# Row-sum inverses through 32x32 transposes, and the diagonal and first sums at other places in the order

## What was changed

The second half of `EO1`, which the rope doesn't use after the start, becomes `TS`. `inverse_sums` transposes the 512 columns of `SUM` in blocks of 32x32 into `TS`, inverts one column of each of the 16 blocks in place, and transposes back a view that repeats each of these columns 32 times. `normalise` is cut in two (`split_context` is its second part), with `add_out` between them or behind, depending on the place. VectorE's `diagonal_sums` are issued before and between the parts of the rope, and GpSimd's `first_chunk_sums` are issued in two parts, the first ahead of the mask of unit 2.

```diff
+        RS, TS = EO[1][:, 0, :], EO[1][:, 1, :]
...
-            def first_chunk_sums(n, p):
+            def first_chunk_sums(n, p, part):
...
-                wait_apart(pool, mask_done, masked_count(n, u + 2), pool_passed)
+                wait_apart(pool, mask_done, masked_count(n, u + 1 + part), pool_passed)
+                if part == 0:
...
+                    pool.tensor_copy(sum0[:, :, 0:P], by_head(u, 0, P)).then_inc(pool_summed, 1)
+                    summed_add(None, done, sum0[:, :, P:CH], by_head(u, P, CH), by_head(u + 1, 0, CH - P))
                 else:
...
+                    summed_add(2, done, sum0[:, :, 3 * P:CH], sum0[:, :, 3 * P:CH], by_head(u + 1, 3 * P, CH))
+                    summed_add(3, done, sum0[:, :, 2 * P:CH], sum0[:, :, 2 * P:CH],
+                               PR[:, (u + 2) % NP, 0:CH].rearrange("p (h s) -> p h s", h=2))
...
-                        if v == 2:
-                            first_chunk_sums(n, p)
+                        if v in (1, 2):
+                            first_chunk_sums(n, p, v - 1)
...
             def inverse_sums(m):
...
-                dve.reciprocal(RS, SUM).then_inc(sums_read, 1)
+                squares = TS.rearrange("p (s j) -> p s j", j=32)
+                dve.transpose(TS, SUM).then_inc(sums_read, 1)
+                dve.wait_ge(sums_read, m + 1)
+                own.add(dve.reciprocal(squares[:, :, 0], squares[:, :, 0]))
+                own.wait()
+                own.add(dve.transpose(RS.rearrange("p (s j) -> p s j", j=32), squares[:, :, 0:1].broadcast_to([P, CH // 32, 32])))
...
                         if before:
                             inverse_sums(m - 1)
+                            normalise(m - 1, 1)
                             add_out(m - 2, b if p == 1 else 1 - b, 0)
-                            normalise(m - 1, 1)
+                            split_context(m - 1, 1)
...
                         inverse_sums(m)
...
+                        else:
+                            normalise(m, 0)
+                            if before:
+                                add_out(m - 1, b if p == 1 else 1 - b, 1)
+                        split_context(m, 0)
...
+                        diagonal_sums(n, p, 0)
                         if more and p == 0:
                             rope_products(i, 0, [(rope_done, i)])
+                        diagonal_sums(n, p, 1)
+                        if more and p == 0:
                             rope_parts(i, 0, ...
-                        diagonal_sums(n, p, 0)
+                        diagonal_sums(n, p, 2)
                         if more and p == 0:
                             rope_products(i + 1, 1, [(rope_done, i + 1)])
-                        diagonal_sums(n, p, 1)
-                        diagonal_sums(n, p, 2)
-                        if more and p == 0:
                             rope_parts(i + 1, 1)
```

More of the change, by code:

```diff
@@ L163, in build @@
         EO.append(sb(att, "EO1", [P, 2, CH]))
-        RS = EO[1][:, 0, :]
+        RS, TS = EO[1][:, 0, :], EO[1][:, 1, :]
         WOr = sb(att, "WOr", [P, 2, D])
@@ L1039, in summed_add @@
                 pool.tensor_tensor(out, a, b, ALU.add).then_inc(pool_summed, 1)
-            def first_chunk_sums(n, p):
+            def first_chunk_sums(n, p, part):
                 u, m, done = PU * p, 4 * n + 2 * p, POOL_SUMS * (2 * n + p)
-                wait_apart(pool, mask_done, masked_count(n, u + 2), pool_passed)
-                if not isinstance(m, int) or m >= 2:
-                    wait_apart(pool, sums_done, m - 1, pool_passed)
-                else:
[L1047 to L1052, removed]
+                wait_apart(pool, mask_done, masked_count(n, u + 1 + part), pool_passed)
+                if part == 0:
+                    if not isinstance(m, int) or m >= 2:
+                        wait_apart(pool, sums_done, m - 1, pool_passed)
+                    else:
+                        pool.wait_ge(v_stored[1], 16)
+                    pool.tensor_copy(sum0[:, :, 0:P], by_head(u, 0, P)).then_inc(pool_summed, 1)
+                    summed_add(None, done, sum0[:, :, P:CH], by_head(u, P, CH), by_head(u + 1, 0, CH - P))
+                else:
+                    summed_add(2, done, sum0[:, :, 3 * P:CH], sum0[:, :, 3 * P:CH], by_head(u + 1, 3 * P, CH))
+                    summed_add(3, done, sum0[:, :, 2 * P:CH], sum0[:, :, 2 * P:CH],
+                               PR[:, (u + 2) % NP, 0:CH].rearrange("p (h s) -> p h s", h=2))
             def full_sums(n, u):
@@ L1222, in inverse_sums @@
                     own.wait()
-                dve.reciprocal(RS, SUM).then_inc(sums_read, 1)
+                squares = TS.rearrange("p (s j) -> p s j", j=32)
[4 more added lines that the diff above has]
+                own.add(dve.transpose(RS.rearrange("p (s j) -> p s j", j=32), squares[:, :, 0:1].broadcast_to([P, CH // 32, 32])))
             def normalise(m, c):
-                dve.wait_ge(sums_read, m + 1)
+                own.wait()
                 dve.wait_ge(ctx_read, m + 1)
@@ L1230, in normalise, with split_context @@
                 own.add(dve.tensor_tensor(cx, cx, RS, ALU.mult))
+            def split_context(m, c):
                 own.wait()
@@ L1233, in normalise @@
                     dve.wait_ge(y_done, m)
-                src = cx.rearrange("p (t s) -> p t s", t=TPC)
+                src = CX[:, c, :].rearrange("p (t s) -> p t s", t=TPC)
                 own.add(dve.tensor_copy(CTh[:], src))
@@ L1375, in body @@
                         inverse_sums(m)
[L1376 to L1383, removed]
+                        if early:
+                            if before:
+                                add_out(m - 1, b if p == 1 else 1 - b, 1)
+                            if p == 0:
+                                attention_stats(0)
+                            else:
+                                for half in range(2):
+                                    new_x_norm(0, half)
+                            normalise(m, 0)
+                        else:
+                            normalise(m, 0)
+                            if before:
+                                add_out(m - 1, b if p == 1 else 1 - b, 1)
+                        split_context(m, 0)
                         if early and p == 0:
@@ L1404, in body @@
                             router_read(0, SD[:, 0, :])
-            steps = B * (2 * 4 + 4 * 2)
+            steps = B * (2 * 4 + 4 * 4)
             body(0, first=True)
@@ L1417, in _ @@
             normalise(M - 1, 1)
+            split_context(M - 1, 1)
             add_out(M - 2, 1, 0)
```

## The computation

```python
q = rope((h @ Wq) as 32 heads of 64);  k, v = 8 groups, each used by 4 heads;  k = rope(k)
scores = 30 * tanh((q @ k.T + alibi) / 8 / 30), causal
probs = softmax(scores, axis=-1)          # exp, divided by the row sum
ctx = probs @ v
x = x + layernorm(ctx @ Wo + bo)          # then the experts: x + layernorm(moe(layernorm(x)))
```

## Where the time went without the edit

| | before |
|---|---|
| median of 3 runs | 1341.61 us (1340.22 to 1343.06) |
| the profiled execution, its own time | 1343.3 us |
| its span in the profile | 1341.6 us |
| granted TensorE clock, mean | 0.982 of full speed |
| busy: TensorE matmul / VectorE / ScalarE / GpSimd | 1257.7 / 1031.1 / 771.3 / 644.8 us |

### One profiled run, no edit

One profiled execution on the slowest core, in us unless ns is written; L12 is line 12 of the kernel. 1 busy time (PEld: TensorE's weight loads), 2 busy tenths in 40 slices (PEclk: granted clock), 3 DMA queues, 4 the chain that ended last, 5 costly groups with the idle time before them and its releaser, 6 DMA issues.

```text
span 1341.6 us, 20495 instructions
## 1 busy us (share of the span) xinstructions
PE 1257.7 (94%) x6448; PEld 819.6 (61%) x6448; DVE 1031.1 (77%) x1250; ACT 771.3 (57%) x976; POOL 644.8 (48%) x550
## 2 busy tenths in 40 slices
PE   5979999999999999999999999999877899999997
PEld 4745555555555555555555555554445788888886
DVE  7739797887978889788897888978988865455455
ACT  4465666767667676676756757666753544242333
POOL 2446555757657685575766668565551420000000
PEclk9989999999999999999999999999888999999998
DMA  4683341514315143251432505225111210000000
GB/s 159 232 269 88 87 93 42 135 35 99 85 48 133 29 104 78 55 133 22 112 72 61 133 16 118 65 62 118 41 55 36 83 36 17 0 0 16 0 16 16
DMA packets 56517, 100.67 MB, mean 75 GB/s; under 512 B 25449, under 2 KB 31977, under 8 KB 56073
## 3 DMA queue, kind: packets, MB, share of 16 engines
q1 hardware_dynamic: 56475, 100.14, 29.3%
HBM read 34.89 MB, written 14.81 MB: 37 GB/s over the span
## 4 chain that ended last, share of the span: by engine, by line
PE 70%; DVE 18%; issue 6%; SPq 2%; DMA 1%; ACT 1%; DVEq 0%; POOL 0%; ACTq 0%
PE PS L456 24%; PE PS L587 17%; PE PS L568 10%; PE PS L569 8%; PE PS L715 6%; PE PS L604 4%; DVE ts L1171 3%; DVE EO L1170 2%; DVE EO L1223 1%; DVE sum L1254 1%; DVE stats L1124 1%; SPq L365 1%; DVE EO L1178 1%; DVE yacc L1281 1%; DVE ST L1186 1%
## 5 line engine op out<-in xcount | busy, mean ns | idle before, releaser
L870 ACT ACTIVATE PR<-PS 128x1024 f32<-128x1024 f32 (+1 forms) x320 | 300.1, 938 | 240.6 <-PE PS L569 104.7
L587 PE MATMUL PS<-PR,VS 128*64 128x512 f32 (+3 forms) x1536 | 322.1, 512 | 1.7 <-ACT CX L884 1.7
L890 ACT ACTIVATE PR<-PR 128x1024 f32<-128x1024 f32 (+1 forms) x320 | 311.0, 972 | 0.0
L568 PE MATMUL PS<-QSa,KKa 128*128 128x512 f32 (+3 forms) x768 | 284.2, 378 | 8.4 <-ACT PR L870 6.9
L1223 DVE RECIPROCAL EO<-PS 128x512 f32<-128x512 f32 x64 | 214.5, 3351 | 90.7 <-PE PS L604 70.7
L1030 POOL TENSOR_SCALAR_AFFINE_SELECT PR<-PR 128x256 f32<-128x256 f32 x256 | 157.3, 636 | 258.5 <-ACT PR L890 258.5
L569 PE MATMUL PS<-QSb,KKb 68*128 68x512 f32 (+3 forms) x768 | 256.7, 350 | 0.0
L568 PEld LDWEIGHTS PS<-QSa,KKa 128*128 128x128 f32 x768 | 147.2, 192 | 166.3 <-ACT PR L870 92.3
L456 PE MATMUL PS<-XTh,WF 128*128 (+1 forms) x528 | 178.9, 400 | 2.1 <-DVE yacc L1434 1.8
L1039 POOL TENSOR_TENSOR sumf<-sumf,PR 128x1024 f32<-128x1024 f32 x64 | 157.0, 2453 | 10.6 <-POOL sumf L1039 8.6
L569 PEld LDWEIGHTS PS<-QSb,KKb 68*128 68x128 f32 x768 | 147.8, 192 | 10.0
(11 more groups left out here) (134 smaller groups left out, 2064.9 us busy)
## 6 DMA issues: line engine op xcount, KB each, us to landing
QSa<-ST SPq DMA_DIRECT2D x256, 128.0 KB, 2.4
QSb<-ST SPq DMA_DIRECT2D x128, 128.0 KB, 2.5
KKa<-ks_scratch SPq DMA_DIRECT2D x64, 128.0 KB
WFr<-in_wf SPq DMA_DIRECT2D x17, 384.0 KB, 3.0
ks_scratch<-ST SPq DMA_DIRECT2D x6, 1024.0 KB, 4.2
v_scratch<-V SPq DMA_DIRECT2D x2, 2048.0 KB, 8.0
KKb<-ks_scratch SPq DMA_DIRECT2D x32, 128.0 KB
VS<-v_scratch SPq DMA_DIRECT2D x16, 256.0 KB, 3.3
```

The lines of the kernel that those rows point to most:

```text
L568: pe.matmul(dst, KKa[b][:, keys], QSa[:, 2 * p + hh, q], start=True, stop=False)
L587: mm = pe.matmul(CTX[DH * hh:DH * (hh + 1), s0 % CH:s0 % CH + w], VS[b][:, t, :], PR[:, u % NP, col:col + w], start=v in CHUNK_START, stop ...
L870: act.activation(PR[:, u % NP, 0:w], SC[:, u % 2, 0:w], ACT.Tanh, scale=1.0 / (CAP * DH ** 0.5)).then_inc(tanh_done, 1)
L890: act.activation(PR[:, u % NP, 0:w], PR[:, u % NP, 0:w], ACT.Exp, scale=CAP).then_inc(exp_done, 1)
```

## Forecast, written ahead of the run

TensorE was taken to bound the loop over the groups. 19 us from the removed wait and 5 us from the shorter inverse made 24 us, less a little for new waits: 1319 us, between 1310 and 1329.

## On the chip

Run time went up by 1.3%.

The kernel became slower: 1358.99 us (median of 4 runs, 1355.09 to 1365.55) against 1342.34 us for the kernel before (now 4 runs), a ratio of 1.0128 with a 95% interval of 1.0077 to 1.0179. The profiled execution took 1355.6 us, with a span of 1353.9 us.

A forecast was written before the change was run, and what follows sets the result against it.

The forecast's parts named there:

- The step that failed: GpSimd's masks in the loop: earlier sums delay the third mask by about 2.5 us, still some 4 us before its matmul.
- The early diagonal sums: VectorE around the rope: TensorE's wait for the last diagonal sum goes, 15 times 1.28 us, 19 us.
- The transposes: Inverse of the row sums: about 1.7 us instead of 3.35, worth 5 us at the start and where attention drains.
- The rival in the forecast: Third mask 1 us late in 32 half-steps, transposes costing the reciprocal's time: 1355 us; slower by over 0.2% had chance 0.04.

## Looking back

### Why the prediction was wrong

The main cause is the place of GpSimd's first sums. With these alone put back behind the third mask, and the rest of the change kept, the kernel took 1318.0 us (ratio 0.983) instead of 1359.0: the moved sums cost 41 us, and the other parts of the change together give 24, as much as the forecast had for them.

**The step that failed** is the one on GpSimd: the earlier sums would hold the third mask back, and the mask would be done some 4 us before its matmul. It asked only who waits for the mask by a semaphore, and put what the move does to VectorE at nothing. Moved up by 0.8 us, the first long sum starts 0.6 us before VectorE's last instruction of the rope (`ST`), where otherwise it starts 0.2 us behind it. VectorE's instruction is then held until the sum ends, 2.74 us instead of 1.30, and those behind it run into the following sums: the scaling of the context (`CX`) takes 1.66 us instead of 0.69. The split of the context ends 24.0 us after the rope's start, instead of 21.4 with the old place, while TensorE asks for it at 21.8. So it waits 2.28 us in nearly every step, where it had waited 1.30 for the diagonal sum. With GpSimd's sums cut to 8 columns (row sums incomplete) `ST`, `CX` and the two instructions of the split (the cast `CTh` and the subtraction `CTl`) had their bare lengths, the wait vanished and the kernel took 1307.3 us. With the sums moved only in the second pair of heads, at whose first units the rope ends, it took 1361.2 us, the whole loss. In the two steps of the changed kernel in which `ST` started 0.19 us ahead of the sum, the second and the last, TensorE had no wait for the split. The trace of the kernel before had the hold in it too: in its first two steps `CTh` took 2.49 us beside a sum, instead of 0.43, and TensorE waited 1.87 us for the split.

The Trainium skill, in "GPSIMD Engine Reference", section "1. Specifications", says that GpSimd shares its SBUF interfaces with VectorE, in contention with VectorE instructions that have two SBUF inputs or run in a two-port mode. The trace agrees for the subtractions and the product (two SBUF operands: `ST` from 1.26 to 2.74 us, `CTl` from 0.72 to 2.75, `CX` from 0.70 to 1.66). The cast was held as well (0.45 to 1.47 us); it has one SBUF input, and no run here shows in which mode it ran. The transposes, at 0.70 and 0.71 us, and the addition out of PSUM, at 1.21 us, were not held beside such sums.

What the step said of the mask itself held. In the kernel before the mask ended 4.3 us ahead of its matmul (517.98 and 522.31). The earlier sums put it 2.6 us later, counted from the rope's start, and TensorE came 1.5 us sooner, so that 0.2 us was left (525.64 and 525.87), and TensorE shows no idle time for it.

**The clock.** Behind the 2.28 us of idling the granted clock fell in eight of twelve steps, to a mean of 0.64 to 0.71 in the 4.8 us after it. In one of them it was 0.51 over the first 3.3 us, close to the level of 1.2 GHz, and matmuls of the projection took 0.41 us there instead of 0.28 at 2.4 GHz. Such steps took 58.3 to 58.6 us, the other four 57.1. Behind the 1.30 us waits of the kernel before the granted clock stayed at 1.00. TensorE's busy time is 12.8 us more than with the first sums put back (1266.5 against 1253.7). The spans of these two profiled executions differ by 40.1 us (1353.9 and 1313.8): 29.8 us of idle time ahead of the output projection and the 12.8 us come to 42.6, and shorter waits for ScalarE's buffers (6.6 us against 10.1) give some of it back.

**The early diagonal sums.** The step held that the wait for the last sum goes, worth 19 us. It does go, but only with the transposes is the time gained: without them the early sums made the kernel slower, 1363.9 us against 1342.3. The split context had 0.15 us to spare in the trace before, and TensorE now came 1.3 us sooner. The split also came later, 24.2 us after the rope's start instead of 23.1, since its cast, which had started 0.13 us ahead of a sum of GpSimd, now started 0.38 us behind the start of it and took 2.50 us instead of 0.43. With the transposes the early sums bring 1336.0 us (ratio 0.995) to 1318.0 (0.983), 18 us by the medians, and a step from 56.3 to 55.1 us. The forecast's sentence that the inverse lies off TensorE's path in the loop was true of the kernel before alone: the time that the transposes save is what pays for the removed wait.

**The transposes.** 1.7 us was forecast for the new inverse, and 1.74 us measured (526.33 + 0.71 less 525.30). Without the new orders of the sums, but with the new places of `add_out`, they made the kernel 7.5 us faster; 5 us was forecast. From the third step on a step took 56.3 us as before. The gain lies in the first two steps (56.1 us each instead of 59.5 and 58.1) and behind the last rope (2.7 us), where a wait of 1.87 us for the split context is gone. What the places of `add_out` are worth by themselves was not run. With the reciprocal back in the changed kernel it took 1404.0 us, so they are no part of the loss.

**The rival in the forecast**, the late mask with slow transposes at 1355 us, named a time near the measured one for the wrong reason: neither the mask nor the transposes made TensorE wait.

### What to carry to other kernels

When an instruction of GpSimd is moved, look at what VectorE runs in the same microseconds, not only at who waits for its result: VectorE's subtractions, products and casts on SBUF can be held until a GpSimd sum ends, and here a start 0.8 us earlier decided 41 us. Before a wait is removed, read the slack of the next thing that the freed engine asks for, from the ends in the timeline; 0.15 us of slack gives nothing. A bundle of reorders is best timed part by part, since two parts here gave 24 us and the third took 41.

### What the runs showed of the hardware

An instruction of VectorE with two SBUF operands, or the cast, that starts during a sum of GpSimd ends only after it: the subtraction `CTl` took 2.75 us instead of 0.72 when it started 0.14 us into a sum of 2.35 us. The hold works both ways: the 768-column sum of GpSimd took 1.83 us where only transposes and the short reciprocal ran on VectorE as it began (at 491.35), and 2.82 us where `ST` had begun 0.19 us before it. A 32x32-block transpose of 512 float32 columns took 0.71 us out of PSUM and out of SBUF alike, and with the reciprocal of 16 columns (0.26 us) it ran beside GpSimd's sums at full length. Behind a TensorE idle time of 2.28 us, repeated once per step, the granted clock fell in two steps of three, so that the wait cost up to 1.5 us more than its length (58.6 against 57.1 us a step). It fell behind all twelve when the sums were moved in the second pair alone, with the same wait.
